# Four result buffers, and adds begun three tiles later, in the expert stage of a gated cross-attention layer

**Profile.** One profiled execution on the slowest core, in us unless ns is written; L12 is line 12 of the kernel. 1 busy time (PEld: TensorE's weight loads), 2 busy tenths in 40 slices (PEclk: granted clock), 3 DMA queues, 4 the chain that ended last, 5 costly groups with the idle time before them and its releaser, 6 DMA issues. The chain is left out here.

```text
span 1444.9 us, 36280 instructions
## 1 busy us (share of the span) xinstructions
PE 1235.5 (86%) x9474; PEld 1023.5 (71%) x9475; DVE 954.7 (66%) x2702; ACT 706.5 (49%) x1652; POOL 717.8 (50%) x1134
## 2 busy tenths in 40 slices
PE   4999999999999998176766788888888898888985
PEld 3999999999999997155555566666666666666764
DVE  4888888888888886522222566666566666666673
ACT  3788888888888886021111233333333333333332
POOL 2377777777777776412222344443434444444443
PEclk9999999999999999588888999999999999999998
DMA  5144444444334336557511555555665555555553
GB/s 148 34 144 152 140 147 135 134 136 134 128 128 132 128 132 208 197 182 204 139 28 28 78 99 92 101 101 90 152 112 101 99 93 100 98 98 95 97 96 55
DMA packets 193900, 169.59 MB, mean 117 GB/s; under 512 B 130996, under 2 KB 174548, under 8 KB 191668
## 3 DMA queue, kind: packets, MB, share of 16 engines
q1 hardware_dynamic: 158592, 112.54, 28.2%
q0 software_dynamic: 32064, 52.46, 19.2%
q10 hardware_dynamic: 3188, 3.89, 0.8%
HBM read 68.95 MB, written 70.27 MB: 96 GB/s over the span
## 5 line engine op out<-in xcount | busy, mean ns | idle before, releaser
L1615 PE MATMUL banks<-w_all,etT 128*128 x1620 | 445.8, 412 | 5.6 <-issue 4.5
L1615 PEld LDWEIGHTS banks<-w_all,etT 128*128 128x128 f32 x1620 | 297.7, 196 | 57.1 <-issue 7.1
L605 POOL DMA_INDIRECT out_dram<-ey,eid x135 | 227.6, 1686 | 153.4 <-DVE ey L1321 66.7
L881 ACT ACTIVATE ey<-psB,ewt 128x256 f32<-128x256 f32 x135 | 64.1, 475 | 460.9 <-DMA out_dram<-ey,eid 435.5
L1635 PE MATMUL psB<-w_all,hgT 128*128 x540 | 166.3, 431 | 124.9 <-ACT hgT L867 90.0
L592 POOL DMA_DIRECT2D et<-routed_rows x135 | 78.1, 578 | 375.7 <-issue 375.7
L1635 PEld LDWEIGHTS psB<-w_all,hgT 128*128 128x128 f32 x540 | 96.0, 193 | 189.3 <-issue 178.5
L1321 DVE SCALAR_TENSOR_TENSOR ey<-psB,ewt,ey 128x256 f32<-128x256 f32 x135 | 65.2, 483 | 238.7 <-ACT ey L881 238.1
L1448 PE MATMUL psB<-vbd,probT 128*128 128x51 f32 x1280 | 155.5, 269 | 0.0
L540 POOL DMA_INDIRECT routed_rows<-rows,slot x128 | 126.3, 986 | 57.6 <-DVE slot L1121 29.0
L1448 PEld LDWEIGHTS psB<-vbd,probT 128*128 128x128 f32 x1280 | 152.9, 192 | 0.0
(11 more groups left out here) (177 smaller groups left out, 2354.3 us busy)
## 6 DMA issues: line engine op xcount, KB each, us to landing
split_weights<-w_part SPq DMA_DIRECT2D x16, 1536.0 KB, 6.2
w_all<-split_weights SPq DMA_DIRECT2D x28, 768.0 KB, 4.4
et<-routed_rows POOLq DMA_DIRECT2D x135, 129.0 KB, 2.6
xb<-in_x_dram SPq DMA_DIRECT2D x32, 256.0 KB, 3.4
w_raw<-in_L_ffn_w_kernel_dram SPq DMA_DIRECT2D x32, 256.0 KB
out_dram<-x SPq DMA_DIRECT2D x64, 128.0 KB, 1.8
w_raw<-in_L_ffn_wo_kernel_dram SPq DMA_DIRECT2D x16, 256.0 KB
cb<-in_ctx_dram SPq DMA_DIRECT2D x32, 77.0 KB
```

The costliest lines, as they stand in the source:

```text
L605: gp.indirect_dma_start(out=out, out_offset=bass.IndirectOffsetOnAxis(ap=eid[:, u % 8:u % 8 + 1], axis=0), in_=ey[:, u % 2, :], in_offset= ...
L1615: m = pe.matmul(banks4[:, bank], etT[:, u % 2, a, c], weight(e, c, w, n), start=(j == 0), stop=(j == len(steps) - 1))
```

**Old kernel.**

| | before |
|---|---|
| time, median of 3 runs | 1445.06 us (1444.88 to 1446.62) |
| the profiled execution, its own time | 1446.46 us |
| its span | 1444.9 us |
| TensorE busy, whole span | 1235.5 us (86%) |
| ScalarE idle before the evacuation of line 881 | 460.9 us, of which 435.5 us ended by the DMA of the adds |
| tiles begun from 700 to 800 us (silu of line 862) | 12 |
| an add, from issue to landing (700 to 1400 us, median) | 3.9 us |
| a transpose by DMA, from issue to landing (the same) | 3.5 us |
| mean granted clock of TensorE | 0.957 of full speed |

**Reference program.**

```python
def _L0_ffn_ref(x, gate_kernel, w0_kernel, w1_kernel, wo_kernel):
    ...
    layer_w0 = jnp.einsum('ble,neh->blnh', x, w0_kernel)      # 256 -> 512
    layer_w1 = jnp.einsum('ble,neh->blnh', x, w1_kernel)      # 256 -> 512
    layer_mult = jax.nn.silu(layer_w0) * layer_w1
    intermediate = jnp.einsum('blnh,nhe->blne', layer_mult, wo_kernel)   # 512 -> 256
    output = jnp.einsum('blne,bln->ble', intermediate, weights)
    return output
x = x + jnp.tanh(g_xattn[0]) * _L0_xattn_ref(...)
x = x + jnp.tanh(g_ffn[0]) * _L0_ffn_ref(_layernorm(x, axis=-1), ...)
```

**Patch.**

`ey` has four buffers in place of two, and the weights `ewt` eight columns in place of four. The evacuation on ScalarE waits for the add of the tile four before in place of two before. GpSimd begins the add of tile t three iterations later in place of four, and two iterations later for a tile transposed by TensorE. The down projection keeps its place; the helper that placed it is split in three (`downs`, `rounds`, `adds`). The wait for the second set of tables comes at the first tile.

```diff
@@ -99,9 +99,9 @@
         tblk_i = sb("tblk_i", [P, MOE_T], I32)
         et = sb("et", [P, 2, RW])
         hs = sb("hs", [P, F])
-        ey = sb("ey", [P, 2, D])
+        ey = sb("ey", [P, 4, D])
         eid = sb("eid", [P, 8], I32)
-        ewt = sb("ewt", [P, 4])
+        ewt = sb("ewt", [P, 8])
         etT = sb("etT", [P, 2, 2, DC, P], F32R)
         hgT = sb("hgT", [P, 2, 2, FC, P], F32R)
         hs16 = sb("hs16", [P, 2, 2, F], U16)
@@ -318,13 +318,35 @@
 
             return t + 1 if t < T1 else t - T2 + T1 + 1
 
+        LAG = 2
+
         def downs(t):
+
+            if not isinstance(t, int):
+                return [LAG]
+            out = []
+            for d in range(max(0, t - LAG), t):
+                runs = d + 1 if on_pe(d) else min(d + LAG, MOE_T - 1)
+                if runs == t:
+                    out.append(t - d)
+            return out
+
+        def rounds(t):
 
             out = []
             if known(t, 2) and not on_pe(t - 2):
                 out.append(2)
             if known(t, 1) and on_pe(t - 1):
                 out.append(1)
+            return out
+
+        def adds(t):
+
+            out = []
+            if known(t, 3) and not on_pe(t - 3):
+                out.append(3)
+            if known(t, 2) and on_pe(t - 2):
+                out.append(2)
             return out
 
         def known(v, least):
@@ -603,7 +625,7 @@
                     before.append((added[u % 2], 16 * (q * (TURN // 2) + u // 2)))
                 after(gp, (ey_done, t + 1), (eid_done, 2 * (t + 1)), *before)
                 gp.indirect_dma_start(out=out, out_offset=bass.IndirectOffsetOnAxis(ap=eid[:, u % 8:u % 8 + 1], axis=0),
-                                      in_=ey[:, u % 2, :], in_offset=None, compute_op=ALU.add).then_inc(added[u % 2], 16)
+                                      in_=ey[:, u % 4, :], in_offset=None, compute_op=ALU.add).then_inc(added[u % 2], 16)
 
             gp.wait_ge(tab_done, 1)
             for done in x1_out:
@@ -617,13 +639,13 @@
             def tile(t, u, q):
                 if below(t, MOE_T - 2):
                     load_rows(t + 2, u + 2)
-                if known(t, 4):
-                    if not known(t, 5):
-                        gp.wait_ge(tab_done, 2)
-                    add_rows(t - 4, u - 4, q)
+                if not known(t, 1):
+                    gp.wait_ge(tab_done, 2)
+                for lag in adds(t):
+                    add_rows(t - lag, u - lag, q)
 
             tiles(gp, tile)
-            for t in range(MOE_T - 4, MOE_T):
+            for t in range(MOE_T - 3, MOE_T):
                 add_rows(t, t % TURN, t // TURN)
             for n, done in enumerate(added):
                 gp.wait_ge(done, 16 * ((MOE_T + 1 - n) // 2))
@@ -876,9 +898,9 @@
 
             def y_evac(t, u, q):
                 act.wait_ge(ey_ps, t + 1)
-                if known(t, 2):
-                    act.wait_ge(added[u % 2], 16 * (q * (TURN // 2) + u // 2))
-                act.activation(ey[:, u % 2], psB[:, D:2 * D], ACT.Copy, scale=ewt[:, u % 4:u % 4 + 1]).then_inc(ey_low, 1)
+                if known(t, 4):
+                    act.wait_ge(added[u % 2], 16 * (q * (TURN // 2) + u // 2 - 1))
+                act.activation(ey[:, u % 4], psB[:, D:2 * D], ACT.Copy, scale=ewt[:, u % 8:u % 8 + 1]).then_inc(ey_low, 1)
 
             last_q = range((E - 1) * DC, NQ)
 
@@ -904,10 +926,10 @@
             def tile(t, u, q):
                 if isinstance(t, int) and t == HALF_UP:
                     fetch_last_up()
-                if isinstance(t, int) and t == HALF_UP + 2:
+                if isinstance(t, int) and t == HALF_UP + LAG:
                     fetch_last_down()
                 silu(t, u)
-                for lag in downs(t):
+                for lag in rounds(t):
                     if lag == 1:
                         g_evac(t - 1, u - 1)
                     else:
@@ -1313,18 +1335,18 @@
                 if known(t, 8):
                     dve.wait_ge(added[u % 2], 16 * (q * (TURN // 2) + u // 2 - 3))
                 dve.tensor_copy(eid[:, u % 8:u % 8 + 1], et[:, u % 2, D:D + 1]).then_inc(eid_done, 1)
-                dve.tensor_copy(ewt[:, u % 4:u % 4 + 1], et[:, u % 2, D + 1:D + 2]).then_inc(eid_done, 1)
+                dve.tensor_copy(ewt[:, u % 8:u % 8 + 1], et[:, u % 2, D + 1:D + 2]).then_inc(eid_done, 1)
 
             def y_sum(t, u):
 
                 dve.wait_ge(ey_low, t + 1)
-                dve.scalar_tensor_tensor(out=ey[:, u % 2], in0=psB[:, 0:D], scalar=ewt[:, u % 4:u % 4 + 1], in1=ey[:, u % 2],
+                dve.scalar_tensor_tensor(out=ey[:, u % 4], in0=psB[:, 0:D], scalar=ewt[:, u % 8:u % 8 + 1], in1=ey[:, u % 4],
                                          op0=ALU.mult, op1=ALU.add).then_inc(ey_done, 1)
 
             e_low(0, 0, 0)
 
             def tile(t, u, q):
-                for lag in downs(t):
+                for lag in rounds(t):
                     if lag == 1:
                         low(t - 1, u - 1, psT[:])
                     else:
```

**After the run.** The kernel now needs 9.8% less time.

| | before | after |
|---|---|---|
| time, median | 1445.84 us (1444.88 to 1451.16, 4 runs) | 1305.93 us (1299.0 to 1308.49, 4 runs) |
| ratio to before, 95% interval | | 0.9018 [0.8977, 0.9059] |
| span of the profiled execution | 1444.9 us | 1297.4 us |
| TensorE busy | 1235.5 us (86%) | 1197.9 us (92%) |
| mean granted clock of TensorE | 0.957 | 0.972 |

The account below looks back on a forecast made before the run. The prediction took evacuations waiting for adds to land as the limit before, TensorE's own work after. Gains of 71 us in later tiles and 54 us in the first 20 made 125 us: 1320 us, range 1285 to 1375 us.

Parts of the forecast that it names:

- The wait for the add's landing holds up ScalarE, behind it VectorE and TensorE: ScalarE's evacuation waits for the add two tiles before, 7.6 to 7.9 us among the first 20 tiles, delaying VectorE and TensorE.
- Either part alone takes the landing out of the loop: Needing the add of four tiles before, or issuing adds earlier, should each remove the add's 3.85 us landing from the loop.
- Later tiles: About 113 tiles after the first 20 go from 5.38 to 4.75 us each, gaining 71 us.
- The less slack that the prediction gave the DMA transposes: Later tiles: transposes by DMA have less slack, one reason for taking 4.75 us a tile where TensorE's own work is 4.60.
- Its other reason for the 0.15 us above 4.60: Later tiles: VectorE and ScalarE together come close to 4.6 us a tile, so 4.75 us was taken.
- First 20 tiles: Twelve tiles in 100 us, 8.3 us each, go to 5.6 us, with lower clock and starting weight loads staying: 54 us.
- The end, three adds in turn, stays: At the kernel's tail, the three adds in turn stay as they are.
- On the other side: GpSimd issues row loads later, input transposes wait about 0.2 us more per tile: about 1470 us; slower by over 0.2%: 0.03.
- The sum: Whole kernel: the gains of the later tiles and the first 20 together, 125 us, giving 1320 us.

**Why the prediction was right.**

The main cause: before the change, each tile waited for a loop that ran from one evacuation over ScalarE, VectorE, GpSimd's row load and the add's landing in DRAM to a later evacuation, and this loop, not TensorE, set the pace. (The evacuation is ScalarE's copy of half of a tile's down projection into a result buffer `ey`; the add is GpSimd's indirect DMA that adds `ey` to the output rows; the row load is the DMA ahead of it in GpSimd's order, which fetches the rows of a later tile.) In the first 20 tiles the loop spanned one tile and took 9.33 us, later about 10.6 us over two tiles, against 4.6 to 4.9 us of TensorE's work. The change gives it more tiles to turn in. Both the loop and the worth of each part were shown by runs: one more tile of delay in the adds of the later tiles, with two buffers, made a turn span one tile and the kernel 542 us slower (1999.67 us), and either half of the change alone, four buffers (1300.87 us) or earlier adds (1304.29 us), brought what the whole change brought (1305.93 us).

The prediction, point by point:

- *The wait for the add's landing holds up ScalarE, behind it VectorE and TensorE.* Right. The waits of the evacuation for adds, 435.5 us before, are gone after the change, and TensorE holds 90% of the chain that ended last.
- *Either part alone takes the landing out of the loop.* Right, by the two runs just named. The prediction did not say why both were enough; it is the number of tiles that the loop spans, three or four with either part. In the first 20 tiles a span of two is enough for the time: with two buffers and all adds three tiles later, 18 evacuations still waited about 3 us each for an add, and the kernel took 1299.35 us in a single run.
- *Later tiles: 71 us, from 5.38 to 4.75 us each.* The mechanism right, the term close: 64.6 us. From the silu of the 22nd tile to that of the last (each tile has one silu), 113 tiles, a tile took 5.46 us on average before ((1422.93 - 806.51) / 113) and 4.88 us after ((1275.33 - 723.50) / 113). After the change half of these tiles took 4.75 us or less from silu to silu, but one pair of silus lay 14.43 us apart (937.10 to 951.53), and that one stretch makes up most of what lies between 4.75 and the mean. The less slack that the prediction gave the DMA transposes fits that stretch, in which VectorE waited 7.81 us for one. Its other reason for the 0.15 us above 4.60, that VectorE and ScalarE together come close to 4.6 us a tile, does not show in the trace: from 1120 to 1260 us, with 29 tiles, TensorE was busy for 136.22 us, 4.70 us a tile, VectorE for 105.85 us, 3.65 us a tile, and ScalarE for 54.02 us, 1.86 us a tile.
- *First 20 tiles: 54 us, from 8.3 to 5.6 us each.* This term was mis-sized: it is 83.0 us up to the 22nd tile's silu. The pace before was taken too low. Twelve silus were read from five windows of 20 us, but one lay across an edge and was counted in two of them; eleven started, 9.1 us each, near the 9.33 us between two evacuations. The pace after was taken too high: the tiles took 4.9 us, because neither the clock nor the weight loads held them up. The granted clock was 0.88 on average from 626 to 806 us before, and 1.00, the level of 2.4 GHz, from 626 to 723 us after, and there TensorE was busy for all of the 97 us.
- *The end, three adds in turn, stays.* Right: 22.0 us from the last tile's silu to the end before (1422.93 to 1444.9), 22.1 us after (1275.33 to 1297.4).
- *On the other side, GpSimd's row loads could come later and hold up the input transposes.* This did not happen: from 640 us on, none of TensorE's waits ended with a row load, and it idled before the input transposes for 7.3 us in all, 20 times, 0.5 us at most.
- *The sum: 125 us, 1320 us.* The traces give 147.6 us, the medians 139.9 us; the profiled execution after the change was the fastest of its four runs. The two terms missed in opposite directions, the early one by 29 us and the later one by 6 us, so that the total came as near as it did is in part luck.

The stall had the look that the Trainium skill describes under "Perfetto Trace Analysis", Optimization Strategy: the same gap repeated for a stretch on an engine that should be saturated can mean that there are too few buffers for the next tile. The trace agrees: TensorE stood idle 2.63 to 3.06 us before the down projection of the tiles at 742, 752 and 761 us, behind ScalarE's waits of 7.6 to 7.9 us. So does the run with four buffers and the adds begun as before, 1300.87 us; the run with two buffers and earlier adds, 1304.29 us, shows that a buffer given back sooner does the same.

That a landing takes long for a small transfer is in the Trainium skill, "DMA: Bandwidth & Descriptors", section on the anatomy of one DMA on the GpSimd path: a fixed part of about 2 us, most of it the confirmation of the last write. By its formula the 128 KB of an add would take 2.3 us, an estimate. With the adds of the later tiles begun one tile later than before, 3.83 us passed from the start of an add to the evacuation that it releases (1106.81 to 1110.64), more than that. GpSimd is busy for 1.60 us of it; the 2.23 us that remain are close to the estimate, but no run here splits them further.

What stays open: the stretch of 14.43 us between two silus in the middle of the stage. In it VectorE waited 7.81 us for a DMA transpose, which had been issued at 930.30 us, and TensorE waited 7.44 us, by the trace for weights. ScalarE had issued fetches of the last expert's weights at 930.29 us. Whether these fetches held up the transpose was tested by no run.

**What to carry to other kernels.**

A wait for a buffer's release can be one link of a loop over several engines that work in order. Follow it from the waiting operation back to itself, measure one turn, and count the tiles that it spans: here the time per tile was about the larger of that quotient and the busiest engine's work, so a step that lengthens the span by one tile can bring everything, and the next one nothing. Adding buffers and giving them back sooner are then two ways to the same thing, and their gains do not add up; and where two transfers share an issuing engine, look at what stands ahead of the late one in its queue.

**What was not expected of the hardware.**

Where the loop spanned one tile, the granted clock was lower too. Its mean was 0.88 in the first 20 tiles before and 1.00 after; with the loop spanning one tile in the later tiles it was 0.82 from 1100 to 1240 us, where 14 tiles passed. These means lie between the two levels. In the later tiles before, where the loop spanned two, it was 1.00 from 840 to 980 us and from 1120 to 1260 us. No run shows that the lower clock added time, since the loop set the pace. The landing of an add, by contrast, hardly cared for load: its median was 3.9 us before, with 26 adds in the 140 us from 1120 to 1260 us, and 3.8 us after, with 30.
